# First attention: TensorE's order within a block of keys becomes scores, two pairs of maxima, scores, values

## The diff under test

Only the order of TensorE's instructions in the first attention (`l == 0`) changes. In a block with both halves, the granule of half 0 now issues its scores first, then its pair of maxima, the turn that may be due, and the next granule's pair; the granule of half 1 issues its scores, its turn and the values. Before, a pair of maxima stood ahead of both scores, and the other one behind both. Blocks with one half keep their order. The second attention (`l == 1`) keeps its own, which had this form already. The order in which VectorE and ScalarE work is the same.

```diff
                         q = u * ng + g + AHEAD[l]
                         both = l == 1 or j < 4
-                        if l == 0 and not (both and half == 1):
+                        if not both:
                             maxima(q)
                         if g == 0:
                             pe.wait_ge(s[f"m_in_{u % 2}{l}"], 32 * (u // 2 + 1))
                         scores(u, g)
-                        if l == 1 and half == 0:
+                        if both and half == 0:
                             maxima(q)
                             turns(q)
                             maxima(q + 1)
-                        elif l == 1:
-                            turns(q)
-                        elif not both:
-                            turns(q)
-                        elif half == 1:
-                            turns(q - 1)
-                            maxima(q)
+                        else:
                             turns(q)
                         if half == 1:
                             if j:
                                 values(u, j - 1)
```

## The program it belongs to

```
q = rope(h @ Wq.T); k = rope(h @ Wk.T); v = h @ Wv.T     # h = scaled, shifted layernorm of x
scores = einsum('bqhd,bkhd->bhqk', q, k) / sqrt(8)
scores = where(triu(ones, k=1), -inf, scores)
out = einsum('bhqk,bkhd->bqhd', softmax(scores), v) @ Wo.T
x = x + ga * out
```

## Baseline

| | before |
|---|---|
| time, median of 3 | 1352.1 us |
| the profiled execution's own time | 1350.46 us |
| its span | 1348.7 us |
| mean granted clock of TensorE | 0.951 |
| TensorE busy | 1150.2 us (85%) |
| VectorE busy | 1063.8 us (79%) |
| ScalarE busy | 868.4 us (64%) |
| maxima matmuls of the first attention (L607), last start | 295.6 us |

### Its profile

How to read it: one execution, slowest core, us unless ns; L and a number is a source line. 1 busy time by engine, 2 the same in 40 slices (tenths; PEclk the granted TensorE clock), 3 DMA queues, 4 the chain that set the end, 5 groups by cost and what they waited for, 6 DMA issues and landing times.

```text
span 1348.7 us, 20415 instructions
## 1 busy us (share of the span) xinstructions
PE 1150.2 (85%) x6774; PEld 604.7 (45%) x6774; DVE 1063.8 (79%) x2048; ACT 868.4 (64%) x1557; POOL 297.5 (22%) x403
## 2 busy tenths in 40 slices
PE   6568888898579887758888888888998999999997
PEld 3222232223367762311111111112776778777876
DVE  7468888873889879488998999985787787777876
ACT  4346666663422322527888888888777787887885
POOL 6564000103000200230000000131033233333323
PEclk9679999998689999768999999999999999999999
DMA  5101111102000000011011010100102212111120
GB/s 147 39 21 37 35 32 37 38 11 67 1 1 0 0 1 0 4 37 28 22 29 26 22 31 22 29 6 4 66 1 64 63 33 63 33 36 60 32 71 24
DMA packets 61378, 42.92 MB, mean 32 GB/s; under 512 B 41080, under 2 KB 50427, under 8 KB 59099
## 3 DMA queue, kind: packets, MB, share of 16 engines
q1 hardware_dynamic: 61274, 41.63, 12.4%
HBM read 23.83 MB, written 1.18 MB: 19 GB/s over the span
## 4 chain that ended last, share of the span: by engine, by line
PE 52%; DVE 19%; ACT 14%; issue 10%; POOL 2%; SPq 1%; DMA 1%; ACTq 0%; DVEq 0%; POOLq 0%
PE PS L658 15%; PE PS L632 6%; ACT PB L1200 6%; PE PS L856 4%; PE PS L990 4%; PE PS L992 4%; PE PS L991 4%; PE PS L607 3%; ACT HMH L1405 3%; DVE HML L1912 3%; ACT XH L1402 2%; DVE X L1725 2%; PE PS L555 2%; DVE NMA L1569 2%; PE PS L848 1%
## 5 line engine op out<-in xcount | busy, mean ns | idle before, releaser
L1200 ACT ACTIVATE PB<-PS 128x512 f32<-128x512 f32 x476 | 258.2, 594 | 50.4 <-PE PS L632 37.6
L1912 DVE TENSOR_TENSOR HML<-XH,HMH 128x512 fp32r<-128x512 f32 x256 | 199.7, 795 | 75.9 <-ACT HMH L1405 73.3
L658 PE MATMUL PS<-PB,VA 128*32 128x512 f32 (+3 forms) x1792 | 253.3, 563 | 0.0
L1402 ACT ACTIVATE XH<-PS,B 128x512 f32<-128x512 f32 x256 | 182.7, 713 | 36.1 <-PE PS L992 34.3
L1205 ACT ACTIVATE PB<-PS 128x1024 f32<-128x1024 f32 (+1 forms) x192 | 149.4, 813 | 87.3 <-PE PS L642 84.4
L1405 ACT ACTIVATE HMH<-PS,B 128x512 fp32r<-128x512 f32 x256 | 184.1, 719 | 0.0
L1554 DVE TENSOR_REDUCE NMA<-PS 128x2 f32<-128x1024 f32 x128 | 156.9, 1225 | 31.4 <-PE PS L601 29.2
L1554 DVE TENSOR_REDUCE NMB<-PS 128x2 f32<-128x1024 f32 x128 | 155.7, 1216 | 0.0
L2262 POOL TENSOR_TENSOR hT<-hT,HX 128x512 f32<-128x512 f32 x64 | 96.2, 1503 | 266.9 <-DVE HX L1921 266.8
L1566 DVE CUSTOM_DVE_ANT_0 HX<-PS,CAUSAL 128x128 f32<-128x128 f32 (+3 forms) x256 | 115.4, 488 | 33.8 <-PE PS L607 32.5
L632 PE MATMUL PS<-QT,KT 64*128 64x512 bf16 x476 | 94.2, 388 | 47.2 <-ACT PB L1200 46.9
(11 more groups left out here) (299 smaller groups left out, 1812.1 us busy)
## 6 DMA issues: line engine op xcount, KB each, us to landing
PB<-chosen SPq DMA_DIRECT2D x16, 1024.0 KB, 4.9
KT<-KP SPq DMA_DIRECT2D x192, 32.0 KB, 2.0
QT<-QP SPq DMA_DIRECT2D x192, 32.0 KB, 2.0
hT<-OT SPq DMA_DIRECT2D x64, 32.0 KB
X<-in_L_attn_x SPq DMA_DIRECT2D x2, 512.0 KB, 5.1
CSV<-in_rope SPq DMA_DIRECT2D x1, 1024.0 KB, 7.7
QT<-ZERO SPq DMA_DIRECT2D x32, 32.0 KB, 2.0
QT<-NMT SPq DMA_DIRECT2D x64, 6.0 KB
```

Source lines behind the costliest of these rows:

```text
L658: last = mm(PS[c0:c0 + 32, 6 + l, q0:512], VA[:, v0:v0 + 32], PB[:, 2 * (j % 2) + half, a, q0:512], start=j == 0, stop=j == (3 if l == 0 a ...
L1200: A(PB[:, 2 * (j % 2) + half, a, :], PS[:, single_at["s", n, a] % 3, :], ACT.Exp).then_inc(s["exp_done1"], 1)
L1402: A(HMF[:, f, :], PS[:, 2 + f, :], ACT.Gelu_apprx_tanh, bias=B1[:, e, f:f + 1])
L1912: V.tensor_tensor(HML[:, at, :], HMF[:, f, :], HMH[:, at, :].bitcast(F32), ALU.subtract).then_inc(s["g_lo"], 1)
```

## Timing with the edit

New time over old: 1.0194, so slower.

| | before | changed |
|---|---|---|
| median | 1354.82 us (4 runs, 1351.56 to 1359.92) | 1380.99 us (4 runs, 1377.27 to 1387.01) |
| ratio | | 1.0194, 95% interval 1.0139 to 1.0249 |
| span of the profiled execution | 1348.7 us | 1375.5 us |
| mean granted clock | 0.951 | 0.940 |
| TensorE, VectorE, ScalarE busy | 1150.2, 1063.8, 868.4 us | 1159.4, 1062.0, 874.9 us |

The kernel is 26 us slower, outside the range of 1359 to 1374. Of the 26.8 us between the two spans, 25.9 have been lost when the last maxima of the first attention are combined. The first combination stands at 64.8 us in both.

A forecast was written before the change was run, and what follows sets the result against it. The prediction took TensorE's order, interrupted by waits for maxima, to set the first attention's pace. A net 0.95 to 1.1 us per head pair, felt by 14.5 of 16, added 14 to 16 us: 1366.5 us, range 1359 to 1374.

The forecast's parts named there:

- That the scores stop hiding the reduction, and TensorE pays in full: First attention, blocks with both halves: scores no longer stand between the pairs; waits of 2.9 us per head pair, against 1.8.
- That the net is 0.95 to 1.1 us per head pair, 14 to 16 us in all: First attention: net loss of 0.95 to 1.1 us per head pair, felt by 14.5 of 16 head pairs: 14 to 16 us.
- That the only term is the wait, with TensorE "at full clock": First attention: TensorE 88% busy at full clock, its order interrupted by waits for maxima; no clock loss was counted.
- That nothing pays it back: First attention and after: one-half blocks are bound by TensorE, later stages start when it ends, so the 14 to 16 us stay.
- The values' waits for ScalarE: First attention, way to the other side: these waits disappear, 0.2 us each, helping towards about 1350 us; faster by over 0.5%: 0.05.

## Review

### Why the kernel became slower, and by more than predicted

The main cause of the 26 us is the bare wait between two adjacent pairs of maxima in TensorE's order. (A pair of maxima is two matmuls whose results VectorE reduces one after the other.) A pair needs the bank that the first half of the pair before is being reduced from. In the block of keys j = 1, where that reduction has 512 columns, the second pair starts 1.25 us after the first, whatever stands between them: this was measured in the old order, the new one, each half of the change and with idle copies in the gap. With only half of the columns reduced it started 0.98 us after. In the old order both scores stood in the gap and left a wait of 0.37 us; in the new order nothing does, and it is 0.87 us. Over a head pair TensorE's waits for reductions rise from 1.8 to 3.0 us, and the steady head pair takes 16.27 instead of 15.08 us. With the waits filled by idle matmuls, which keeps the clock up, this alone loses 16.9 us in the first attention, up to its last combined maxima; the changed kernel's two profiles lose 25.9 and 23.0 us there.

- **That the scores stop hiding the reduction, and TensorE pays in full.** Right, and the term was well sized: 2.9 us of waits per head pair were predicted, as 0.86, 0.86, 0.45 and 0.74 us in the four blocks with both halves, and 3.0 were measured, as waits of 0.87, 0.87, 0.57 and 0.75 us. Only one half of the change costs 0.43 to 0.49 us per head pair (1363.88 us with the second scores moved alone, 1365.7 us with the first scores moved alone, beside 1355.82).
- **That the net is 0.95 to 1.1 us per head pair, 14 to 16 us in all.** Slightly low: 1.19 us, or 16.9 us for the order alone, of which 1.5 fall on the first two head pairs. Added to the 1352.1 us that the prediction started from, this is 1369.0 us, inside its range.
- **That the only term is the wait, with TensorE "at full clock".** This is the step that failed. The prediction took the clock of the kernel before, 1.00 in this stretch, as given, and put what the bare waits do to it at nothing. With bare waits of 0.87 us the clock fell to half in four of the last 13 head pairs in one profile of the changed kernel and in one of them in the other, and at the start it rose to full later (at 92 and 97 us instead of 86.5 us). A fall costs a head pair 1.35 us (17.62 instead of 16.27), less than half of the 3.4 us that it lasts, probably since TensorE would have waited in part of that time anyway. In the first profile 25.9 us measured, less 16.9 for the order alone, is 9.0 us: 5.4 in the four slow head pairs, 2.9 at the late start, and the rest in four head pairs of 16.4 us. In the second it is 6.0 us, 4.6 of them at the start. Taken to the attention's last exponentials it is 7.4 us in both (26.1 less 18.7). By the Trainium skill, "TensorE: Matmul & The Clock Gate", section "A second HAM failure mode: psum-queue depth-cycling", frequent micro-idles between groups of matmuls that cycle through PSUM banks make the clock go back and forth between its two levels; the traces here agree, in that filling these idles took the falls away.
- **That nothing pays it back.** Right. The values' waits for ScalarE, which stood at 2.7 us in 180, didn't disappear: waits for ScalarE came to 10.8 us in one profile of the changed kernel and 6.6 in the other. With VectorE's reductions halved the cost of the order grew from 1.19 to 1.45 us per head pair, so spare time on VectorE doesn't buy it back either.

What stays open is the clock's share of the whole time. With the waits filled the kernel took 1377.93 us and the changed one 1379.79 us beside it, which their intervals don't separate, and 1377.93 us is itself outside the predicted range. The stretch from the first attention's last exponentials to the second's first ones took 285.7 us in the profile before, 292.2 in the one with the waits filled, and 286.0 and 292.2 in the two of the changed kernel, at a mean clock of 0.86 where it was short and 0.84 where it was long. The one long profile of the changed kernel and the one with the waits filled are alike there, and their spans differ by 7.2 us, about the clock's share in the attention; whether filling the waits makes the long form more frequent, no run shows.

### What to carry to other kernels

Where a producer waits for its own earlier output to be read, the distance between two such products is set by the reader (1.25 us here with a reduction of 0.69 us, 0.98 us with one of 0.42), and the time between them is free: put independent work of about that length there, and avoid putting the two products side by side. Price a reordering by what stood in each wait before and what stands there after. Where it makes bare waits in TensorE's order, add a term for the clock, read from stretches at either level, and widen the range upwards.

### What the runs showed of the hardware

TensorE's clock fell at waits that are far shorter than the fall itself. From 120 us to the last combined maxima the two profiles of the changed kernel have six falls of some 3.4 us. Each began within 0.3 us of the end of a wait of 0.87 us, and 2.4 us earlier another such wait had ended; in most head pairs two such waits brought no fall. From 120 to 300 us TensorE was busy for 148 and 146 of 180 us in these two. With one half of the change alone (waits of 0.66 and 0.58 us at most, busy for 155 us) and with the waits filled (0.36 us at most, busy for 168 us) it didn't fall there. The same order gave four slow head pairs in one execution and one in another, so such a kernel has a scatter of its own.

The 1.25 us from pair to pair are made up of 0.41 us from the start of the first pair's matmuls to the start of the reduction (221.11 to 221.52), 0.69 us of reduction, and 0.15 us from its end to the next matmul. It was the same to within 0.01 us in block j = 1 of all five kernels with full reductions.
